# Attention value products in steps of four units, with three waits moved, in a two-layer kernel on eight cores

### What does this kernel compute?

```
# layer 0: attention of x (56 tokens) over ctx (1500 rows), softmax, router and 3 experts, a gate
x = x + gate * (routed @ out_w + out_b)
# layer 1: cross attention with 16 heads of 8
xq  = ada_ln(x, cond);  xkv = ada_ln(ctx, cond)
q = xq @ Wq + bq;  k, v = split(xkv @ Wkv + bkv)
scores = einsum('bqhd,bkhd->bhqk', q, k) / sqrt(8)
attn = softmax(scores)
out = einsum('bhqk,bkhd->bqhd', attn, v)
return x + (out @ Wp + bp)
```

### Which lines change?

The value products go in steps of four units (two neighbours and the two that lie six units on) instead of two: 13 steps instead of 24, where the last group ends with two steps of two units. They are placed after units 9, 13 and 16 of a group, in the last one after 9, 11, 12 and 13. Beside that three things move: the sum and what follows it comes one unit later (SUM_AFTER), GpSimd adds the shift to the residual (xres) after the split of the third set of maxima instead of after the first, and the first value projection of the second batch comes behind the first two maxima products instead of ahead of them.

```diff
--- before.py
+++ after.py
@@ -57,14 +57,15 @@
 SETS = [(g, HW * (g % 2) + 2 * k, 2, KT * g + k * HU) for g in range(HALVED) for k in range(2)]
 SETS += [(g, HW * (g % 2), HW, KT * g) for g in range(HALVED, GROUPS)]
 
-STEPS = [(KT * g + i, KT * g + HU + i) for g in range(HALVED) for i in range(HU)]
-STEPS += [(n, n + 1) for n in range(HALVED * KT, UNITS, 2)]
+STEPS = [tuple(KT * g + h * HU + 2 * i + k for h in range(2) for k in range(2)) for g in range(GROUPS) for i in range(HU // 2)]
+STEPS[-1:] = [(UNITS - HU - 2 + k, UNITS - 2 + k) for k in range(2)]
 FIRST = 2 * NC + 2
 LEAD = 2
 EXTRA = 2
 FREE_BANKS = UNITS - 8
-VALUES_AFTER = (8, 10, 11, 13, 14, 16)
-SUM_AFTER, Y_AFTER, COPY_AT = 6, 12, 5
+VALUES_AFTER = (9, 13, 16)
+VALUES_LAST = (9, 11, 12, 13)
+SUM_AFTER, Y_AFTER, COPY_AT = 7, 12, 5
 VALUES_COPY = range(6, 6 + TPC)
 TAIL = 14
 HV = NF * H + E
@@ -129,8 +130,10 @@
 def values_at(n):
 
     def place(k):
-        g, i = divmod(k, HU)
-        return KT * g + (VALUES_AFTER[i] if g < GROUPS - 1 else VALUES_AFTER[0] + i)
+        g, i = divmod(k, HU // 2)
+        if k < (GROUPS - 1) * HU // 2:
+            return KT * g + VALUES_AFTER[i]
+        return UNITS - KT + VALUES_LAST[k - (GROUPS - 1) * HU // 2]
     return [k for k in range(len(STEPS)) if place(k) == n]
 
 
@@ -387,13 +390,14 @@
                 pool.wait_ge(sem("nm_first"), k)
                 nc.gpsimd.tensor_tensor(nm_parts[:, at, 1], nm[:, at], nm_parts[:, at, 0], ALU.subtract).then_inc(sem("nm_ready"), 1)
 
-            split_maxima(1)
+            for k in range(1, 4):
+                split_maxima(k)
             pool.wait_ge(sem("x1_ready"), 1)
             pool.wait_ge(*been_read("yc"))
             for b in range(B):
                 at = slice(b * T, b * T + T)
                 g.tensor_scalar(xres[:, at], x1T[:, at], yc[:, b:b + 1], None, ALU.add).then_inc(sem("xres_ready"), 1)
-            for k in range(2, len(SETS)):
+            for k in range(4, len(SETS)):
                 split_maxima(k)
 
 
@@ -626,7 +630,6 @@
                     last.then_inc(sem("qs_ready"), 1)
             keys(1, 1)
             keys(1, 2)
-            value_projection(1, 0)
 
 
             def maxima(n):
@@ -745,6 +748,7 @@
                     spread_maxima(0)
                 maxima(k)
                 if k == 1:
+                    value_projection(1, 0)
                     value_projection(1, 1)
                     pe.wait_ge(sem("qblk_ready3"), 1)
                 if 2 < k < FIRST - 1:
```

### Where does the old version spend its time?

One profiled execution on the slowest core, in us unless ns is written; L12 is line 12 of the kernel. 1 busy time (PEld: TensorE's weight loads), 2 busy tenths in 40 slices (PEclk: granted clock), 3 DMA queues, 4 the chain that ended last, 5 costly groups with the idle time before them and its releaser, 6 DMA issues.

```text
span 98.8 us, 2647 instructions; the slowest of 8 cores (97.7 to 98.8 us)
## 1 busy us (share of the span) xinstructions
PE 87.9 (89%) x999; PEld 61.6 (62%) x1001; DVE 68.2 (69%) x204; ACT 58.5 (59%) x143; POOL 16.7 (17%) x49
## 2 busy tenths in 40 slices
PE   5998899999949998999998896998999899979941
PEld 1665346899738686886754474666776667757730
DVE  1457486889822989879899998686988879403030
ACT  5136332842016666769999797667765957697310
POOL 7300000000660200000986404010101010100000
PEclk9999999999999999999999999999999999999995
DMA  2899981268952069779735699200000000000000
GB/s 59 137 264 244 281 286 72 27 199 185 225 197 75 16 168 301 183 212 211 170 111 131 163 258 236 56 0 0 7 0 0 0 7 0 15 3 3 7 0 12
DMA packets 4697, 11.17 MB, mean 113 GB/s; under 512 B 1065, under 2 KB 1321, under 8 KB 4684
## 3 DMA queue, kind: packets, MB, share of 16 engines
q1 hardware_dynamic: 4684, 10.99, 44.2%
HBM read 6.31 MB, written 0.07 MB: 65 GB/s over the span
## 4 chain that ended last, share of the span: by engine, by line
PE 56%; DMA 19%; DVE 10%; SPq 6%; issue 4%; ACT 2%; POOL 1%; DVEq 0%; ACTq 0%; POOLq 0%
PE bank L709 11%; PE bank L652 9%; DMA rB<-r_scr 9%; DMA pd<-D 8%; DVE mx L1177 7%; PE bank L687 7%; SPq L270 6%; PE bank L476 5%; PE bank L468 5%; PE bank L720 3%; DMA r_scr<-rT 2%; PE bank L730 2%; PE bank L507 2%; PE bank L579 2%; PE bank L597 2%
## 5 line engine op out<-in xcount | busy, mean ns | idle before, releaser
L1177 DVE TENSOR_REDUCE mx<-bank 112x1 f32<-112x500 f32 x48 | 30.2, 672 | 4.8 <-PE bank L652 4.5
L652 PE MATMUL bank<-kst,qblk 98*128 98x500 bf16 x48 | 17.5, 379 | 0.3 <-DVE mx L1177 0.2
L687 PE MATMUL bank<-qblk,kst 98*128 98x112 bf16 x192 | 17.0, 213 | 0.6 <-ACT qblk L772 0.6
L687 PEld LDWEIGHTS bank<-qblk,kst 98*128 98x128 bf16 x192 | 13.1, 98 | 6.4 <-ACT qblk L772 1.2
L918 ACT ACTIVATE ctxT<-bank 125x448 f32<-125x448 f32 x18 | 9.5, 544 | 4.6 <-PE bank L687 4.5
L709 PE MATMUL bank<-ctxT,vs 125*32 125x112 f32 x144 | 10.2, 265 | 0.0
L433 PE MATMUL bank<-warm 128*128 128x512 bf16 x20 | 7.5, 468 | 1.2 <-DVE warm L992 1.2
L821 ACT ACTIVATE vs<-bank,rstd 125x128 f32<-125x128 f32 x24 | 7.0, 377 | 1.3 <-PE bank L476 1.3
L652 PEld LDWEIGHTS bank<-kst,qblk 98*128 98x128 bf16 x48 | 4.8, 102 | 4.5 <-issue 2.9
L918 ACT ACTIVATE pd<-bank 125x448 f32<-125x448 f32 x12 | 6.3, 542 | 2.1 <-PE bank L687 2.1
L468 PE MATMUL bank<-ctxT,wsc 128*128 128x500 f32 x12 | 6.1, 608 | 1.4 <-DVE kr L1085 1.4
(11 more groups left out here) (207 smaller groups left out, 171.9 us busy)
## 6 DMA issues: line engine op xcount, KB each, us to landing
kst<-kpc SPq DMA_DIRECT2D x24, 187.5 KB, 3.7
rB<-r_scr SPq DMA_DIRECT2D x2, 750.0 KB, 7.4
ctxn<-ctx SPq DMA_DIRECT2D x6, 224.0 KB
pd<-D SPq DMA_DIRECT2D x1, 513.5 KB, 4.3
pe<-E SPq DMA_DIRECT2D x1, 512.0 KB, 9.4
pd<-D SPq DMA_DIRECT2D x1, 449.5 KB, 7.6
pf<-F SPq DMA_DIRECT2D x1, 449.5 KB, 9.0
pc<-C SPq DMA_DIRECT2D x1, 448.0 KB, 8.4
```

The costliest lines, as they stand in the source:

```text
L652: mm(bank[maxima_bank(n)][:, 0:CH], qblk[:, b, w, :], kst[b][:, w, c * CH:(c + 1) * CH], start=True, stop=True).then_inc(sem("a_full"), 1)
L687: last = mm(score_bank(n)[:, j * W2:(j + 1) * W2], kst[b][:, w, t * KP:t * KP + KW], qblk[:, b, w, 0:W2], start=True, stop=True)
L1177: v.tensor_reduce(mx[:, n // NC, n % NC:n % NC + 1], bank[maxima_bank(n)][0:W2, 0:CH], AX.X, ALU.max).then_inc(sem("a_free"), 1)
```

### How long did it take before?

| | us |
|---|---|
| median of 3 runs | 101.39 (101.1 to 102.19) |
| the profiled execution, its time | 100.61 |
| the profiled execution, span of the slowest core | 98.8 |
| spans of all cores | 97.7 to 98.8 |
| TensorE busy | 87.9 (89%) |
| VectorE busy | 68.2 (69%) |
| ScalarE busy | 58.5 (59%) |
| GpSimd busy | 16.7 (17%) |
| one reduction to a maximum on VectorE, mean of 48 | 0.672 |
| one exponential on ScalarE, mean of 12 to 18 | 0.54 |

### What was predicted before the run?

TensorE was taken to bound the kernel from 62 us to the end. Savings of 2.7, 0.9, 0.3 and 0 us sum to 3.9, less 0.9: 3.0 us gained, predicted 98.4 us, range 97.0 to 100.4.

### Faster or slower?

Run time went down by 3.2%.

The changed kernel took 98.75 us (98.25 to 100.66, 4 runs) against 101.62 us for the kernel before in the same session: ratio 0.968, with a 95% interval of 0.959 to 0.977. That is 2.9 us faster where 3.0 was forecast. The profiled execution took 98.45 us, its slowest core spans 96.6 us (98.8 before), and TensorE was busy for 87.9 us in both. Executions in which the cores of a die were granted a lower clock and ended late count in the medians but not in the ratios, so a ratio is not always the quotient of two medians.

A forecast was written before the change was run, and what follows sets the result against it.

The forecast's parts named there:

- The value steps: Value products on TensorE: a step of four units saves 0.25 us over two of two, 11 merges, 2.7 us.
- VectorE as the first suspect: Between value steps TensorE asks for maxima every 0.41 us, faster than VectorE (0.67) and ScalarE (0.54) serve; 0.9 us off.
- The waiting sums: Sums one unit later hide most of about 0.4 us of waiting three times; counted 0.3 us because of score banks.
- xres ahead of the split: GpSimd's xres additions before the split left TensorE idle 0.87 us at the spread; moving them saves 0.9 us.
- The value projection: Moving the value projection shifts work that TensorE still does: 0 us.
- The way to slower: Longer value bursts starve ScalarE and VectorE; value-free units lose 8 us, 5.5 stays, ending at 103.0 us; slower 0.05.

### Why the total was right and the shares were not

**The main cause.** The kernel is faster because two kinds of wait of TensorE went, not because its value products go in fewer steps. In the part behind the score operand, which takes 53.31 us before and 51.17 after (median of eight cores), moving GpSimd's residual addition alone saved 0.87 us and moving the sums alone 0.95 us; all three moves with steps of two units saved 1.88 us, and the steps of four on top of them 0.26 us. The steps alone, without the moves, cost 0.43 us. TensorE's waits in this part, core 2, in the kernel before (us in total, times, longest):

```profile
PE bank L720 <- ACT pf L911: 1.5, 4, 0.4
...
PE bank L663 <- POOL nm_parts L388: 0.9, 1, 0.9
```

and in the changed kernel, where the spread has no line any more:

```profile
PE bank L723 <- ACT pf L915: 0.5, 2, 0.4
```

**The value steps (the step that failed).** I priced a merge of two value steps at 0.25 us, from the distance of two maxima products with and without a value step, multiplied by 11 merges, and took 0.9 us off the whole for slower partners: some 1.8 us net. Measured: 0.26 us. Where it came and where it did not, with the three moves in both kernels (medians of eight cores; the change is steps of four less steps of two):

| stretch | merges | change, us | change with half exponentials, us |
|---|---|---|---|
| to the first sum | 3 | +0.20 | -0.16 |
| first to second sum | 3 | -0.07 | -0.45 |
| second to third | 3 | +0.16 | -0.03 |
| third to fourth | 2 | -0.50 | -0.49 |

The whole gain of the steps lies in the last stretch, and there it is the forecast price: 2 x 0.25 us. In that stretch TensorE makes no maxima products and no spreads, and the scores have four banks instead of two. Which of these lets the price through was not separated. In the three others, with whole exponentials, they saved next to nothing or cost up to 0.20 us. (Medians of parts: they add up to 0.21 us here and not to 0.26.) Two things were missing in the forecast.

First, the price is 0.14 us for the adjacent value products and 0.11 us for the product behind them, and not every merge saves it whole. A maxima product behind a value step costs 0.32 instead of 0.21 us. The small spread of the maxima used to ride along right behind a value step, for 0.10 us; with wider spacing one in two stands alone, costs 0.19 and has a maxima product of 0.32 behind it as well, some 0.20 us more. With ScalarE's work halved (which leaves out half of the exponentials), so that it rarely held TensorE, the twelve units between the first two sums gained 0.45 us (9.76 to 9.31), not 0.75. The Trainium skill, "TensorEngine Tiling (Array Packing)", Key Properties, says that changing the tiling mode, not just the tile, drains TensorE. By that rule adjacent value steps cost no more than a merged one, and the trace agrees: the same 24 steps placed in pairs took the same 51.17 us as the merged ones. Why a spread that stands alone slows the product behind it is not shown.

Second, ScalarE takes back most of the rest. The changed kernel has runs of three to five units without value products. TensorE could go through such a unit in 0.41 us, but an exponential takes 0.54 us and there are two score banks, so TensorE is never more than two units ahead. Waits of the score products' weight loads in the changed kernel, core 0, 55 to 86 us (us in total, times, longest):

```profile
PEld bank L690 <- ACT ctxT L922: 1.3, 4, 0.3
PEld bank L690 <- ACT qblk L776: 1.2, 3, 0.4
...
PEld bank L690 <- ACT P0T L922: 0.6, 1, 0.6
PEld bank L690 <- ACT pd L922: 0.3, 1, 0.3
```

and in the kernel with the moves but steps of two, core 2, same stretch:

```profile
PEld bank L687 <- ACT qblk L773: 0.5, 1, 0.5
...
PEld bank L687 <- ACT pd L919: 0.3, 1, 0.3
PEld bank L687 <- ACT ctxT L919: 0.3, 1, 0.3
```

That is 3.4 us in nine waits against 1.1 us in three. A weight load runs beside the products, so only a part of such a wait is lost time; what was lost is told by the halved exponentials, with which the steps of four were worth 1.04 us instead of 0.26. So ScalarE took back at least 0.78 us. By my reading of the chain, the value products that used to stand behind units 10 and 11 of a group had covered the way of the new maxima through ScalarE (an exponential of 0.54 us, then a copy of 0.35); with them gone the first score products of the next group wait.

**VectorE as the first suspect (failed).** I named its maxima, 0.67 us each, ahead of ScalarE. Halving every maximum in the changed kernel, which took 6.1 us of work off VectorE between 61 and 87 us, left 9.87 us from one sum to the next.

**The waiting sums (mis-sized).** I saw about 0.4 us of waiting three times and counted only 0.3 us in all, since I thought the score banks would keep TensorE from using the time. Moving the sums alone saved 0.95 us. A sum that waits for the copy of the accumulator leaves TensorE idle for 0.38 us and then costs 0.65 us in the chain instead of 0.45; one unit later it does neither, in the first two of four groups.

**xres ahead of the split (right).** 0.9 us forecast from 0.87 us of idle time ahead of the spread, 0.87 us measured with this move alone.

**The value projection (right, not run alone).** I counted 0 for its move. The first maxima product starts 0.9 us earlier, yet from the first score operand product to the first spread it is 8.6 us in both kernels. The other two moves make 1.82 of the 1.88 us of all three, so at most some hundredths are left for it.

**The way to slower (partly there).** I feared that the units without value products would run at the pace of VectorE's maxima. They are held by ScalarE instead, and the loss stays near the saving. The steps alone made the back part 0.43 us longer, most of it (0.35) between the second and the third sum. In that kernel the score products' weight loads waited for ScalarE for 3.1 us in eight waits (core 0, 55 to 86 us), against one of 0.5 us in the kernel before (core 2, 55 to 88 us), which makes ScalarE the likely cause; no run isolates it. I had also counted eight such units in each of four groups, but the maxima products end ten units before the last of the 48.

So the match of 2.9 us with 3.0 is luck, in three parts. The steps were worth 1.5 us less than forecast and the sums 0.65 us more, which leaves the 2.14 us of the back part. The other 0.7 us between the medians lies ahead of it, and no experiment assigns it to the change. The eight cores came there at 42.6 us before and 42.0 after (medians), but at 41.5 in the kernel with the sums moved alone, whose code ahead of that point is the one of the kernel before: scatter alone is enough for it. In another session, against more executions of the kernel before, the kernel with the pairs, whose back part is the changed kernel's to the hundredth, had a ratio of 0.987 (0.981 to 0.993), nearer to 1.3 than to 3 per cent.

### What carries over to other kernels?

Price a merge by what stands on both sides of the seam: a small operation that rode along right behind the merged work may cost more once it stands alone (here 0.10 us, then 0.19 and a slower product behind it). Work that is taken out of a stretch also took time that a slower partner used, so hold the partner's time per unit (here 0.54 us per exponential) against what is left of the unit (0.41 us) before counting the saving; the number of buffers (two score banks) says after how many units it bites. A wait that an engine shows just ahead of an operation can be cheap to move: one unit of other work between the copy and the sums was worth 0.95 us, eleven merges 0.26. And split a total that comes out right into its parts before trusting the reasons.

### What did the hardware show unexpectedly?

The value products take 0.90 us in one step of 32 instructions and in two adjacent steps of 16 (lines 712 and 710 of the two kernels), and the back part is 51.17 us in both: the semaphore wait and signal between them cost nothing that can be seen.

In some cores the granted clock falls early, and its mean over a stretch then lies between the levels of 1.2 and 2.4 GHz (0.5 and 1.00). In the changed kernel core 0 has a mean of 0.74 from 19 to 23 us, after TensorE had been idle for 0.57 us of the 5 us before; core 4 was idle for 0.29 us and has 1.00. The idle time alone does not decide it, as cores 2 and 5 of the kernel with the three moves and steps of two show:

```profile
core 2: us, PE busy (x) PEld busy (x) DVE busy (x) ACT busy (x) POOL busy (x), PEclk, DMA share, GB/s
14.00:19.00 5.00, 4.71 (x36) 3.58 (x34) 3.71 (x17) 2.67 (x9) 0.00 (x0) 1.00 0.13 47
19.00:23.00 4.00, 4.00 (x22) 3.81 (x23) 2.94 (x13) 1.53 (x5) 0.00 (x0) 0.65 0.71 202
```

```profile
14.00:19.00 5.00, 4.08 (x30) 3.18 (x31) 2.90 (x12) 1.99 (x7) 0.00 (x0) 1.00 0.22 86
19.00:23.00 4.00, 3.82 (x36) 3.48 (x36) 3.52 (x16) 2.69 (x8) 0.00 (x0) 1.00 0.53 139
```

Here the core that was idle for 0.29 us fell to 0.65 and the one that was idle for 0.92 us kept 1.00. What makes the clock fall is open. It bears on the metric: core 0 of the changed kernel comes to the back part at 43.3 us and core 4 at 41.2, and in the kernel with the three moves the two cores whose clock fell, 2 and 7, have the longest spans, 96.5 and 96.8 us. How much of this is the clock and how much the data that came later was not separated.
